# A routed two-expert layer on one core: when the second table of tiles is made, and in what order SP's queue sends its loads

## The chip, the cores and the metric

The kernel runs on one core of a Trainium2 chip. The metric is the device time of one execution in microseconds. Before the change it is 227.08 us, the median of three runs (226.46 to 228.6).

## What is computed

The input `x` is 16 sequences of 128 tokens with 128 features. Two residual blocks follow one another. The first is a linear map with a LoRA mix per sequence, then a gated linear recurrence over time (16 heads of 8), a layer norm and an output projection. The second sends each sequence through one of eight gated layers and then each token through the best two of eight small networks:

```python
x = x + attn(cond(x, cond_8, ...), Wq, Wk, Wv, Wg, Wo, gamma, beta)   # h = a*h + k*v over time, y = q.h
c = cond2(x, cond_8, W_up, W_gate, W_down, ...)                       # one of 8 experts per sequence
logits = einsum('bth,eh->bte', c, router_w)
v, i = top_k(logits, 2)
h1 = gelu(einsum('bth,efh->btef', c, w1) + b1)                        # 8 experts, 128 -> 512
out = einsum('btef,ehf->bteh', h1, w2) + b2                           # 512 -> 128
x = x + sum(out[chosen two] * softmax(v))
```

The kernel computes only the two chosen experts of each token, so it has to sort 4,096 (token, expert) rows by expert while it runs.

## The kernel before, in words

All is fp32 but biases and counts. The 2,048 tokens are worked on in four groups (`g` = 0 to 3) of four sequences. For each group the scan (`scan`, `times_q` on the vector engine DVE, `key_value` on POOL), the layer norm, the residual and the per-sequence expert (`up_gate`, `hidden`, `down`) run, then the router (`best_two` to `place`), which gives every row its place in a DRAM table `routed`, with one region per expert. POOL writes a group's rows there by eight indirect DMAs (`scatter(g)`, counted on `s_scatter[g % 2]`).

Tiles of 128 rows of `routed` are then **jobs**: there are 39, each of one expert. A job's loads are its tile (`load_job`, by SP, 65 KB into one of 12 slots) and its first weight matrix (`load_weights`, 256 KB, by SP or by the activation engine ACT as `act_loads` says, into one of `WEIGHTS` slots). Each load first reads a number from a table into a register. TensorE (PE) does for each job `turn(j)` (a transpose, line 1070), `up(j)` (four 128-wide products, line 1080) and `down_of(j)` (line 1092), in the order `turn(j+1)`, `up(j)`, `down_of(j-2)` (`both(j)`). DVE copies the transposed tile (`row_in`) and weights the result (`row_out`), ACT does the gelu, POOL writes the result rows by an indirect DMA (`put`).

Which tile is a job's, and of which expert, isn't known before the counts are. So the jobs come in three phases, `PHASES`: 0 to 8 from the rows of groups 0 and 1, 9 to 14 (`EARLY` is 15) with the rows of group 2, and 15 to 38 with all rows. For each phase DVE makes a table in four steps of small one-partition instructions: `tiles_of` and `ends_of` (how many whole tiles each expert has), `rows_of` (the table `jrow`, `jwex`; it raises `jobs_ready`), and `hand_out` (what has been given out, for the next phase). The last phase takes partly filled tiles too. Their ends must hold padding, so SP writes eight padding blocks to `routed` (`pad_experts`, line 245) once `pads_ready` is raised, and waits for them and for the scatters of group 3 (lines 346 and 347) before it loads the tile of job 15.

SP sends everything in the order written: four weights, tiles 0 to 8 with weights 4 to 8, then a wait for `jobs_ready` 2 and for group 2's scatters, tiles 9 to 14 with weights 9, 10, 11 and 13 between them (ACT sends 12 and 14), the padding, then tile 15 and so on. A weight load of job `j` waits for `up(j - WEIGHTS)`. `w1j`, the weights' slots, lies in one half of the scan's state buffer, which has room for eight.

Of the kernel before, what the change touches and what calls it, by code (L numbers as in the profile page):

```python
# [33 lines left out]
JOBS = (NT * TOPK + E * (P - 1)) // P  # L34
RING = 3
SLOTS = 4 * RING
WEIGHTS = 2 * RING
SPREAD = 3
NOWHERE = 1 << 20
BUG, BDO, B2O, NBIAS = 0, E * 2 * H2, E * (2 * H2 + P), E * (2 * H2 + 2 * P)  # L40
# [9 lines left out]
PHASES = ((0, 9), (9, 6), (15, JOBS - 15))  # L50
EARLY = PHASES[2][0]
ONE_OUT = 12
# [7 lines left out]
def adaln_attn_ffn_kernel(nc, xT, x_rows, w_first, w_rest, w_spread, w_upgate, w_down, w_down_d, w_1, w_2, small, cond_row, cond_T,  # L60
# [6 lines left out]
    with ExitStack() as ctx:  # L67
# [3 lines left out]
        def sem(name):  # L71
            return ctx.enter_context(nc.semaphore(name))
# [95 lines left out]
        late = state[:, :, :, :].rearrange("p g e t -> p g (e t)")  # L168
        w1j = late[:, 0, 0:WEIGHTS * FF].rearrange("p (r f) -> p r f", r=WEIGHTS)
        y0 = late[:, 1, 0:NT].rearrange("p (g t) -> p g t", g=NG)  # L170
# [22 lines left out]
        S = {n: sem(n) for n in names}  # L193
# [5 lines left out]
        s_ug = [sem(f"s_ug{n}") for n in range(2 * GB)]  # L199
        s_w1j = [sem(f"s_w1j{r}") for r in range(WEIGHTS)]  # L200
        s_y = [sem(f"s_y{i}") for i in range(len(PIECES))]
# [27 lines left out]
        def down_place(j):  # L229

            return (B_XVQ[0] if j < ONE_OUT else (B_Y, B_ROW[0], B_ROW[1])[j % RING])[:, 0:P]
# [15 lines left out]
        def load_weights(eng, j):  # L247
            e = eng.value_load(jwex[0:1, j:j + 1], min_val=0, max_val=E - 1)
            if j >= WEIGHTS:
                eng.wait_ge(S["pe_jh"], j - WEIGHTS + 1)  # L250
            eng.dma_start(w1j[:, j % WEIGHTS, :],
                          w_1[bass.ds(e, 1), :, :].rearrange("e p f -> p (e f)")).then_inc(s_w1j[j % WEIGHTS], 16)

        def act_loads(j):

            return j >= ONE_OUT and j % 2 == 0

        def load_results(eng, k, y):

# [8 lines left out]
        def _(sp):  # L268
# [52 lines left out]
            def load_job(j):  # L321
                row = sp.value_load(jrow[0:1, j:j + 1], min_val=0, max_val=DUMMY + (E - 2) * P)
                if j >= SLOTS:
                    sp.wait_ge(S["res_ready"], j - SLOTS + 1)
                sp.dma_start(jin[:, j % SLOTS, :], routed[bass.ds(row, P), :]).then_inc(s_job[j % SLOTS], 16)
# [9 lines left out]
            for j in range(4, PHASES[1][0]):  # L335
                load_weights(sp, j)
                load_job(j)
            sp.wait_ge(S["jobs_ready"], 2)
            sp.wait_ge(s_scatter[0], 2 * (16 * GB * TOPK))
            for j in range(PHASES[1][0], EARLY):  # L340
                load_job(j)
                if not act_loads(j):
                    load_weights(sp, j)
            pad_experts(sp)
# [95 lines left out]
        def _(act):  # L440
# [157 lines left out]
            for j in range(5, JOBS):  # L598
                gelu(j)
                later = j + WEIGHTS  # L600
                if later == EARLY + 1:
                    act.wait_ge(S["jobs_ready"], 3)
                if later < JOBS and act_loads(later):
                    load_weights(act, later)
# [4 lines left out]
        def _(dve):  # L609
# [82 lines left out]
            def hidden(g, n):  # L692
                bank, r = row_bank(g, n), n
                dve.wait_ge(S["silu_done"], g * GB + n + 1)
                if g < NG - 1:
                    dve.tensor_tensor(hid[:, r, :], silu_sb[:, r, :], bank[:, H2:2 * H2],
                                      ALU.mult).then_inc(S["hid_ready"], 1)
                    return
                dve.scalar_tensor_tensor(gated[:, r, :], silu_sb[:, r, :], 1.0, bank[:, 0:H2],
                                         ALU.add, ALU.mult).then_inc(S["up_gated"], 1)  # L700
                dve.wait_ge(S["up_gated"], n + 1)
                dve.scalar_tensor_tensor(hid[:, r, :], gated[:, r, :], 0.5, bank[:, H2:2 * H2],
                                         ALU.mult, ALU.mult).then_inc(S["hid_ready"], 1)
# [43 lines left out]
            def tiles_of(phase):  # L747

                first, cmp = (1, ALU.is_ge) if phase < 2 else (0, ALU.is_gt)
                link(dve.tensor_tensor(cmp16[:, :, :], cnt[:, :].unsqueeze(2).broadcast_to([1, E, NB]),  # L750
                                       jno[0:1, 1:2, first:first + NB].broadcast_to([1, E, NB]), cmp))
                link(dve.reduce_sum(ctiles[:, :], cmp16[:, :, :], AX_X))
                if phase:
                    link(dve.tensor_tensor(ctiles[:, :], ctiles[:, :], done[:, 0:E], ALU.subtract))
# [10 lines left out]
            def rows_of(phase):  # L765

                first, n = PHASES[phase]
                jx, js, j_row = jex[:, 0:n], jst[:, 0:n], jno[:, 1, 0:n]
                link(dve.tensor_tensor(jge[:, 0:n, :], cends[:, 1:E + 1].unsqueeze(1).broadcast_to([1, n, E]),
                                       jno[:, 0, 0:n].unsqueeze(2).broadcast_to([1, n, E]), ALU.is_le))  # L770
                link(dve.reduce_sum(jx, jge[:, 0:n, :], AX_X))
                link(dve.tensor_tensor(jge[:, 0:n, :], jge[:, 0:n, :], onward[:, :].unsqueeze(1).broadcast_to([1, n, E]), ALU.mult))
                link(dve.reduce_sum(js, jge[:, 0:n, :], AX_X))
                link(dve.tensor_scalar(jwex[:, first:first + n], jx, float(E - 1), None, ALU.min))
                dve.scalar_tensor_tensor(jrow[:, first:first + n], js, first_row[:, :], j_row,
                                         ALU.add, ALU.add).then_inc(S["jobs_ready"], 1)

            def hand_out():

                link(dve.tensor_tensor(done[:, 0:E], done[:, 0:E], taken[:, :], ALU.add))  # L780
                link(dve.tensor_tensor(step_on[:, :], done[:, 1:E + 1], done[:, 0:E], ALU.subtract))
                link(dve.tensor_scalar(step_on[:, :], step_on[:, :], float(P), float(REGION), ALU.mult, ALU.add))
                link(dve.tensor_scalar(first_row[:, :], done[:, 0:1], float(P), None, ALU.mult))

            def row_in(j):
                r = j % SLOTS
                dve.wait_ge(S["pe_jx"], j + 1)
                dve.tensor_copy(jT[:, j % RING, :], J_X[:, 0:P]).then_inc(S["jT_ready"], 1)  # L788
                if j >= SLOTS:
                    dve.wait_ge(s_put[r], 16 * (j // SLOTS))  # L790
                dve.tensor_copy(jidx[:, r:r + 1], jin[:, r, P:P + 1].bitcast(U32)).then_inc(S["idx_ready"], 1)  # L791

            def row_out(j):
                r = j % SLOTS
                dve.wait_ge(S["pe_jo"], j + 1)
                if j >= SLOTS:
                    dve.wait_ge(s_put[r], 16 * (j // SLOTS))
                dve.tensor_scalar(res[:, r, :], down_place(j), jin[:, r, P + 1:ROW], None,  # L798
                                  ALU.mult).then_inc(S["res_ready"], 1)
# [16 lines left out]
            for p in range(NG - 1):  # L816
                g = p + 1
                cut_states(g)
                scan(g, 0)
                scan(g, 1)  # L820
                if p:
                    best_two(p - 1)
                    places_of_best(p - 1)
                    choose(p - 1)
                norm_stats(p)
                times_q(g, 0)
                if p:
                    place(p - 1)
                residual(p)
                scan(g, 2)  # L830
                times_q(g, 1)
                scan(g, 3)
                times_q(g, 2)
                if p == NG - 2:
                    tiles_of(0)
                    ends_of(0)
                hidden(p, 0)
                scan(g, 4)
                hidden(p, 1)
                times_q(g, 3)  # L840
                scan(g, 5)
                if p == NG - 2:
                    rows_of(0)
                    hand_out()
                hidden(p, 2)
                times_q(g, 4)
                scan(g, 6)
                hidden(p, 3)
                times_q(g, 5)
                scan(g, 7)  # L850
                times_q(g, 6)
                times_q(g, 7)
# [8 lines left out]
            row_in(1)  # L861
            residual(g)
            row_in(2)
            tiles_of(1)
            ends_of(1)
            row_in(3)
            row_out(0)
            hidden(g, 0)
            hidden(g, 1)
            row_in(4)  # L870
# [2 lines left out]
            row_in(5)  # L873
            hidden(g, 3)
            row_out(2)
            rows_of(1)
            hand_out()
            best_two(g)
            places_of_best(g)
            choose(g)  # L880
# [4 lines left out]
            dve.tensor_copy(padr[:, :], padf[:, :]).then_inc(S["pads_ready"], 1)  # L885
            row_in(7)
            row_out(4)
            tiles_of(2)
            ends_of(2)
            row_in(8)  # L890
# [333 lines left out]
```

## Time and profile before

| what | value |
|---|---|
| median of three runs | 227.08 us (226.46 to 228.6) |
| the profiled execution | 226.13 us, span 224.2 us |
| PE busy | 181.6 us, 81% of the span |
| DVE busy | 126.5 us, 56% |
| POOL busy | 120.1 us, 54% |
| ACT busy | 91.6 us, 41% |
| mean granted clock of PE | 0.911 |

Times inside the span are in us from its start; the execution takes 1.93 us more than its span. In the trace `x_sb<-routed` is a tile load, `state<-w` a weight load, `routed<-pad` a padding block, `routed<-rows,slot` a scatter, `mixed<-wdd,jidx` a result's put. PE matmuls and weight loads overlap, and the idle time of an engine stands in brackets with what ended it. The granted clock is 1.00 at 2.4 GHz and 0.50 at 1.2 GHz.

### The profile page before, as it was taken

The page shows a single profiled execution, that of the slowest core. Times are in us where ns is not written, and L with a number is a line of the kernel's source. Part 1 is how long each engine was busy: PE and PEld are TensorE (multiplying, and loading weights), DVE is VectorE, ACT ScalarE, POOL GpSimd, SP SyncE. Part 2 cuts the span into 40 slices and gives each one's busy share as a digit, 9 for nine tenths or more (in the row PEclk, how much of TensorE's full clock was granted, in tenths as well). Part 3 has the DMA queues.
Part 4 walks back from the last instruction along what each step waited for, and adds up shares of the span by engine and source line. Part 5 has one row for each costly group of instructions (what it writes and reads, how often), then busy time and mean ns, then how long its engine had stood idle before and what let it go on. Part 6 is the DMA issues. An engine that isn't in the chain of part 4 may idle for free.

```text
span 224.2 us, 5334 instructions
## 1 busy us (share of the span) xinstructions
PE 181.6 (81%) x1322; PEld 148.7 (66%) x1322; DVE 126.5 (56%) x421; ACT 91.6 (41%) x261; POOL 120.1 (54%) x125
## 2 busy tenths in 40 slices
PE   0897899899979943997899998953999999999100
PEld 0342463489349812985799998943999999999100
DVE  0238994789988999798654586310232223332145
ACT  2354403452565252214453374540465646566000
POOL 5024679429887967740267537773155544445500
PEclk9999976999999995599799999996799999999855
DMA  5938289669967992126454147763667677620097
GB/s 135 382 113 236 80 263 337 219 197 287 389 266 220 313 310 79 56 66 187 111 166 130 36 136 204 203 186 106 157 197 229 187 212 226 170 76 29 20 319 242
DMA packets 28585, 41.90 MB, mean 187 GB/s; under 512 B 4195, under 2 KB 13928, under 8 KB 28169
## 3 DMA queue, kind: packets, MB, share of 16 engines
q1 hardware_dynamic: 23200, 32.50, 47.9%
q10 hardware_dynamic: 3020, 4.75, 7.1%
q0 software_dynamic: 2336, 4.31, 5.7%
q8 instruction: 13, 0.21, 0.4%
q14 instruction: 16, 0.13, 0.2%
HBM read 34.18 MB, written 7.82 MB: 187 GB/s over the span
## 4 chain that ended last, share of the span: by engine, by line
PE 64%; DVE 10%; issue 8%; DMA 8%; POOL 5%; ACT 3%; SPq 0%; ACTq 0%; POOLq 0%
PE bank L1080 16%; PE bank L1092 15%; PE bank L964 6%; POOL state L378 3%; PE bank L948 3%; DMA state<-mixed 2%; PE bank L1070 2%; PE bank L980 2%; PE bank L915 2%; DMA state<-v_rows 2%; DMA x_sb<-xT 2%; DVE state L654 2%; PE bank L992 2%; POOL xr L385 2%; DVE prod L661 2%
## 5 line engine op out<-in xcount | busy, mean ns | idle before, releaser
L527 ACT ACTIVATE prod<-bank,small_sb 128x128 f32<-128x128 f32 x156 | 44.5, 368 | 41.7 <-PE bank L1080 41.1
L409 POOL DMA_INDIRECT mixed<-wdd,jidx x39 | 37.8, 969 | 40.0 <-DVE jidx L791 29.0
L1080 PE MATMUL bank<-prod,state 128*128 128x128 f32 x312 | 43.7, 286 | 0.0
L378 POOL TENSOR_TENSOR state<-state,k_sb 128x512 f32<-128x512 f32 x29 | 35.9, 1272 | 13.4 <-DMA state<-v_rows 13.4
L1092 PE MATMUL bank<-w,prod 128*128 x312 | 42.0, 280 | 0.0
L798 DVE TENSOR_SCALAR wdd<-bank,x_sb 128x128 f32<-128x128 f32 x39 | 13.7, 350 | 47.5 <-PE bank L1094 47.4
L1080 PEld LDWEIGHTS bank<-prod,state 128*128 128x128 f32 x312 | 40.3, 202 | 0.1
L1092 PEld LDWEIGHTS bank<-w,prod 128*128 128x128 f32 x312 | 38.8, 196 | 0.0
L654 DVE TENSOR_TENSOR_SCAN state<-bank,state 128x512 f32<-128x512 f32 x32 | 38.6, 1215 | 0.2
L400 POOL DMA_INDIRECT routed<-rows,slot x32 | 31.5, 984 | 11.8 <-issue 8.4
L964 PE MATMUL bank<-x1T,wug 128*128 128x128 f32 x128 | 20.3, 308 | 1.4 <-ACT x1T L481 1.3
L661 DVE TENSOR_TENSOR prod<-state,bank 128x512 f32<-128x512 f32 x32 | 21.0, 669 | 0.0
L964 PEld LDWEIGHTS bank<-x1T,wug 128*128 128x128 f32 x128 | 17.9, 216 | 3.1 <-issue 3.1
L1070 PE MATMUL bank<-small_sb,x_sb 128*128 128x128 f32 x39 | 11.7, 299 | 7.6 <-issue 6.2
L788 DVE COPY prod<-bank 128x128 f32<-128x128 f32 x39 | 11.1, 284 | 10.4 <-PE bank L1070 10.3
L980 PE MATMUL bank<-wd,hid 128*128 x64 | 14.2, 310 | 0.0
L1070 PEld LDWEIGHTS bank<-small_sb,x_sb 128*128 128x128 f32 x39 | 5.8, 148 | 9.8 <-issue 9.4
L948 PE MATMUL bank<-prod,small_sb 128*32 128x512 f32 x64 | 10.3, 731 | 1.6 <-DVE prod L661 1.6
L494 ACT ACTIVATE c_sb<-bank 128x128 f32<-128x128 f32 x16 | 4.4, 277 | 17.2 <-PE bank L986 17.2
L915 PE MATMUL bank<-x_sb,wf 128*128 128x512 f32 x8 | 6.3, 876 | 6.0 <-DMA x_sb<-xT 6.0
L980 PEld LDWEIGHTS bank<-wd,hid 128*128 128x128 f32 x64 | 9.8, 193 | 0.9 <-issue 0.8
L982 PEld LDWEIGHTS bank<-wd,hid 128*128 128x128 f32 x64 | 9.7, 192 | 0.0
(149 smaller groups left out, 242.0 us busy)
## 6 DMA issues: line engine op xcount, KB each, us to landing
state<-v_rows SPq DMA_DIRECT2D x29, 256.0 KB, 5.3
state<-w SPq DMA_DIRECT2D x25, 256.0 KB
wug<-w_upgate SPq DMA_DIRECT2D x16, 256.0 KB, 5.5
state<-w ACTq DMA_DIRECT2D x14, 256.0 KB
x_sb<-routed SPq DMA_DIRECT2D x39, 65.0 KB, 2.3
w<-w SPq DMA_DIRECT2D x1, 2048.0 KB, 9.9
wdd<-w_down_d SPq DMA_DIRECT2D x1, 1024.0 KB, 8.7
v_rows<-v_sb SPq DMA_DIRECT2D x4, 256.0 KB, 2.3
```

Source lines behind the costliest of these rows:

```text
L378: pool.tensor_tensor(state[:, g % 2, e, :], state[:, g % 2, e, :], k_sb[:, grp(g)], ALU.mult).then_inc(S["kv_ready"], 1)
L400: pool.indirect_dma_start(out=routed, out_offset=bass.IndirectOffsetOnAxis(ap=slot[:, g % 2, i, k:k + 1], axis=0), in_=rows[:, g % 2, i, k ...
L409: pool.indirect_dma_start(out=mixed, out_offset=bass.IndirectOffsetOnAxis(ap=jidx[:, r:r + 1], axis=0), in_=res[:, r, :], in_offset=None, ...
L527: last = act.activation(actT[:, r, c * P:(c + 1) * P], up_bank(j)[:, c * P:(c + 1) * P], ACT.Gelu, bias=b1[:, bass.ds(e * FC + c, 1)])
L654: dve.tensor_tensor_scan(st, hka(g)[:, :], st, 0.0, ALU.mult, ALU.add).then_inc(S["scanned"], 1)
L661: dve.tensor_tensor(prod[:, e, :], state[:, g % 2, e, :], xvq(g)[:, :], ALU.mult).then_inc(S["prod_ready"], 1)
L948: last = pe.matmul(B_Y[32 * j:32 * j + 32, :], sel[:, e, :], prod[:, e, :], start=(r == 0), stop=(r == 1))
L964: pe.matmul(bank[:, c * P:(c + 1) * P], wug[:, half * GB + n, c * P:(c + 1) * P], x1T[:, n * P:(n + 1) * P], start=(c == 0), stop=False, s ...
L980: pe.matmul(bank[:, 0:P], hid[:, r, c * P:(c + 1) * P], w_of_c[:, 0:P], start=(c == 0), stop=False, skip_group_check=True)
L1070: pe.transpose(J_X[:, 0:P], jin[:, j % SLOTS, 0:P], ident).then_inc(S["pe_jx"], 1)
L1080: last = pe.matmul(up_bank(j)[:, c * P:(c + 1) * P], w1j[:, j % WEIGHTS, c * P:(c + 1) * P], jT[:, j % RING, :], start=(c == 0), stop=(c = ...
L1092: pe.matmul(down_place(j), actT[:, j % RING, c * P:(c + 1) * P], w2[:, bass.ds(e * (FC * P) + c * P, P)], start=(c == 0), stop=False)
```

## The change

`WEIGHTS` goes from 6 to 8. `rows_of(1)` moves from behind `row_out(2)` to behind `row_out(0)`, ahead of group 3's four `hidden`. `hand_out` of the first phase moves from the scans of group 3 to just ahead of `tiles_of(1)`; that of the second from behind `rows_of(1)` to just ahead of `tiles_of(2)`. SP sends weights 9 and 10 before it waits for group 2's scatters, then tiles 9 to 14 in a row, then weights 11, 12 and 13, then the padding. ACT sends 14, 18, 20 and every even one after it (before: 12, 14, 16, ...), each two jobs sooner in its own order, and waits for `jobs_ready` 2 before weight 14; SP sends the others.

```diff
-WEIGHTS = 2 * RING
+WEIGHTS = 8
...
-            return j >= ONE_OUT and j % 2 == 0
+            return j % 2 == 0 and (j == EARLY - 1 or j >= EARLY + RING)
...
             sp.wait_ge(S["jobs_ready"], 2)
+            for j in range(PHASES[1][0], ONE_OUT - 1):
+                load_weights(sp, j)
             sp.wait_ge(s_scatter[0], 2 * (16 * GB * TOPK))
             for j in range(PHASES[1][0], EARLY):
                 load_job(j)
+            for j in range(ONE_OUT - 1, EARLY):
                 if not act_loads(j):
                     load_weights(sp, j)
             pad_experts(sp)
...
-                if later == EARLY + 1:
+                if later == EARLY - 1:
+                    act.wait_ge(S["jobs_ready"], 2)
+                if later == EARLY + RING:
                     act.wait_ge(S["jobs_ready"], 3)
...
                     rows_of(0)
-                    hand_out()
...
             row_in(2)
+            hand_out()
             tiles_of(1)
             ends_of(1)
             row_in(3)
             row_out(0)
+            rows_of(1)
             hidden(g, 0)
...
             row_out(2)
-            rows_of(1)
-            hand_out()
             best_two(g)
...
             row_in(7)
             row_out(4)
+            hand_out()
             tiles_of(2)
```

The lines below `load_job` are five further down in the changed kernel for DVE (`rows_of` at 774 to 780 instead of 769 to 775); SP's keep their numbers.

SP, from the load of tile 8 on. `x_sb<-routed` is a tile, `state<-w` a weight, `jrow` and `jwex` the tables that are read for them. Before:

```order
L325 DMA x_sb<-routed 128x130
L322 TENSOR_LOAD jrow [waits s_scatter0,jobs_ready]
L322 ISA x2
L325 ISA
L325 DMA x_sb<-routed 128x130
L248 TENSOR_LOAD jwex
L248 ISA x2
L251 ISA
L251 DMA state<-w 128x512
L322 TENSOR_LOAD jrow
```

And in the changed kernel:

```order
L325 DMA x_sb<-routed 128x130
L248 TENSOR_LOAD jwex [waits jobs_ready]
...
L251 DMA state<-w 128x512
L322 TENSOR_LOAD jrow [waits s_scatter0]
L322 ISA x2
L325 ISA
L325 DMA x_sb<-routed 128x130
L322 TENSOR_LOAD jrow
```

The two waits are apart now, with two weight loads between them, and the tiles follow one another.

DVE, from the last step of the second phase's `ends_of`. Before:

```order
L762 SCALAR_TENSOR_TENSOR onward<-taken,step_on 1x8 [waits dve_chain]
L788 COPY prod<-bank 128x128 [waits pe_jx,dve_chain]
L791 COPY jidx<-x_sb 128x1
L798 TENSOR_SCALAR wdd<-bank,x_sb 128x128 [waits pe_jo]
L699 SCALAR_TENSOR_TENSOR gated<-silu_sb,bank 128x256 [waits silu_done]
L702 SCALAR_TENSOR_TENSOR hid<-gated,bank 128x256 [waits up_gated]
```

And in the changed kernel:

```order
L803 TENSOR_SCALAR wdd<-bank,x_sb 128x128 [waits pe_jo]
L774 TENSOR_TENSOR jge<-cends,jno 1x48
L776 TENSOR_REDUCE jex<-jge 1x6 [waits dve_chain]
L777 TENSOR_TENSOR jge<-jge,onward 1x48 [waits dve_chain]
L778 TENSOR_REDUCE jst<-jge 1x6 [waits dve_chain]
L779 TENSOR_SCALAR jwex<-jex 1x6 [waits dve_chain]
L780 SCALAR_TENSOR_TENSOR jrow<-jst,first_row,jno 1x6 [waits dve_chain]
L704 SCALAR_TENSOR_TENSOR gated<-silu_sb,bank 128x256 [waits silu_done]
```

The six steps of `rows_of(1)` stand ahead of the first `hidden` of group 3, where they stood behind the last.

DVE ahead of the third phase's table, in the changed kernel (before, the `wdd` row was followed by the `cmp` row at once):

```order
L803 TENSOR_SCALAR wdd<-bank,x_sb 128x128
L785 TENSOR_TENSOR done<-done,taken 1x8
L786 TENSOR_TENSOR step_on<-done 1x8
L787 TENSOR_SCALAR step_on<-step_on 1x8
L788 TENSOR_SCALAR first_row<-done 1x1
L755 TENSOR_TENSOR cmp<-cnt,jno 1x128
```

The four steps of `hand_out` have moved between `row_out(4)` and `tiles_of(2)`.

## Rows read from the trace of the kernel before

**Rows 1.** The page: busy tenths of PE in 40 slices of 5.6 us.
```profile
PE   0897899899979943997899998953999999999100
```

**Rows 2.** The chain that ended last, in order of time: start, us, what.
```profile
148.56 6.17 issue
154.73 0.45 PE bank L1070
155.18 1.82 PE bank L1080 x8
...
161.64 0.89 PE bank L1080 x8
...
163.60 0.89 PE bank L1080 x8
```

**Rows 3.** SP's own waits in the whole span: us in total, times, longest.
```profile
SPq L339 <- DMA routed<-rows,slot: 6.1, 1, 6.1
...
SPq L322 <- DVE jrow L775: 3.5, 1, 3.5
SPq L347 <- DMA routed<-pad: 2.6, 1, 2.6
```

**Rows 4.** Timeline of SP's issues: start, us (first to last), queue, line, what, how many.
```profile
118.38 0.34 SPq L325 DMA_DIRECT2D x_sb<-routed  x1
129.11 0.34 SPq L325 DMA_DIRECT2D x_sb<-routed  x1
...
140.73 8.72 SPq L245 DMA_DIRECT2D routed<-pad  x8
152.78 0.36 SPq L325 DMA_DIRECT2D x_sb<-routed  x1
153.90 0.36 SPq L251 DMA_DIRECT2D state<-w  x1
155.14 1.44 SPq L325 DMA_DIRECT2D x_sb<-routed  x2
```

**Rows 5.** Timeline of POOL: the last scatter of group 2, the last of group 3.
```profile
121.00 0.97 POOL L400 DMA_INDIRECT routed<-rows,slot  x1 [0.30 <-issue]
...
142.75 0.97 POOL L400 DMA_INDIRECT routed<-rows,slot  x1 [0.30 <-issue]
```

**Rows 6.** Timeline of DVE and PE around the tables (start, us, engine, line, shapes, idle).
```profile
115.16 0.35 DVE L798 TENSOR_SCALAR wdd<-bank,x_sb 128x128 f32<-128x128 f32 x1 [0.57 <-PE bank L1094]
...
128.29 0.15 DVE L780 TENSOR_TENSOR done<-done,taken 1x8 f32<-1x8 f32 x1
...
128.91 0.14 DVE L783 TENSOR_SCALAR first_row<-done 1x1 f32<-1x1 f32 x1
...
135.91 0.35 DVE L798 TENSOR_SCALAR wdd<-bank,x_sb 128x128 f32<-128x128 f32 x1 [0.44 <-PE bank L1094]
...
138.48 0.30 PE L1070 MATMUL bank<-small_sb,x_sb 128*128 128x128 f32 x1 [0.66 <-DVE prod L788]
```

**Rows 7.** Landing of the tile issued at 155.14; landing of all 39 puts.
```profile
DMA to landing us min/median/max: 1.8/1.8/1.8
...
DMA to landing us min/median/max: 2.1/3.2/5.2
```

**Rows 8.** Windows: the columns end with PE's granted clock, DMA share, GB/s.
```profile
105.00:107.00 2.00, 1.71 (x10) 0.37 (x11) 1.64 (x16) 1.16 (x3) 0.00 (x0) 0.67 0.34 82
107.00:109.00 2.00, 2.00 (x10) 2.00 (x11) 0.91 (x6) 0.00 (x0) 0.00 (x0) 0.50 0.25 54
```

**Rows 9.** Windows, the same columns: before PE's pause, in it and after it.
```profile
135.00:137.00 2.00, 2.00 (x21) 1.99 (x20) 1.45 (x7) 1.14 (x4) 1.61 (x2) 1.00 0.91 242
...
151.00:153.00 2.00, 0.00 (x0) 0.00 (x0) 0.00 (x0) 0.00 (x0) 1.39 (x3) 1.00 0.11 37
...
155.00:157.00 2.00, 2.00 (x10) 2.00 (x10) 0.35 (x2) 0.00 (x0) 0.00 (x0) 0.50 0.51 154
...
160.50:161.00 0.50, 0.50 (x7) 0.50 (x6) 0.00 (x0) 0.27 (x2) 0.50 (x1) 1.00 0.74 254
```

## The prediction, made before the changed kernel was run

> **What bounds the kernel now.** I read the slices of the page first. PE is nearly full but for a few places; one lies late, in the 27th and 28th slice (digits 5 and 3), about 146 to 157 us [rows 1]. In the chain of waits that place is 6.17 us long: from 148.56 to 154.73 PE does nothing, and the profile names no engine that it waits for ("issue"), which in this loop means a load [rows 2]. It is the transpose of job 15's tile, the first of the third phase. From there to the end of the job loop, 52 us later, the chain is PE and nothing else, so what is taken from the pause comes off the end.
>
> Then I asked who holds tile 15 back. SP issued it at 152.78, after the last of eight padding blocks had been issued over 8.72 us from 140.73 [rows 4]; SP's own last wait there, 2.6 us, ended on those blocks [rows 3]. The last block was issued at about 140.73 + 8.72 - 0.34 = 149.1, its wait ended at 149.45 + 2.6 = 152.05, so 2.95 us after it, and 0.73 us more went into reading the table and issuing. The tile's landing and PE's start took 154.73 - 152.78 = 1.95.
>
> The other release of tile 15 is group 3's scatters. The last was issued at 142.75. How long one takes to land I read from group 2: SP began to wait at 118.38 + 0.4 = 118.8 (its last issue) and waited 6.1 us, to 124.9 [rows 3, 4]; the last of those scatters was issued at 121.00 [rows 5]. That is 3.9 us. So group 3 is down at 142.75 + 3.9 = 146.65, over 5 us before the padding. The padding is late only because SP is: 129.11 is when its first tile of the second phase goes out [rows 4], held by a table that DVE finished 3.5 us after the scatters were down, at 128.4 [rows 3].
>
> **The change part by part.**
>
> *The table.* Its six steps ended at 128.4; now they follow `row_out(0)`, which ended at 115.5 [rows 6], a little later for the `hand_out` that goes ahead of it; they end near 117.1. SP comes to that wait at 118.8 and no longer waits. Group 3's first `hidden` would start 0.1 to 0.3 us later; PE has other work there (a job and three products) and I cost it at nothing. If that cover were gone it would be at most the 1.4 us of the six steps.
>
> *SP's queue.* Issues stand 1.10 us apart (a pair of tiles, 1.44 - 0.34; 152.78 to 153.90 is 1.12) [rows 4]. New sequence: tile 8 at 118.38, weights 9 and 10 by 120.7, wait for the scatters to 124.9, tile 9 at 124.9 + 0.73 = 125.6, tiles 10 to 14 to 131.1, weights 11, 12, 13 at 132.2, 133.3, 134.4. With eight slots weight 13 needs only `up(5)`, which PE has done well before 134. The padding starts at 135.5 and not 140.73, so 5.2 us sooner. Its last block goes out at 143.9 and is down at 143.9 + 2.95 = 146.8, beside the scatters' 146.65. Tile 15 is issued at 147.5 and PE can have it at 149.45.
>
> *What is late next.* PE comes to it at 148.56 plus its delays. `hand_out` is four steps, 128.29 to 129.05, 0.76 us [rows 6]. The first copy left the scans of group 3, where the last `hidden` waits for ACT anyway: nothing gained. The second copy now stands ahead of `tiles_of(2)`, where DVE is nearly without a gap; 0.44 us of idle ahead of a `row_out` [rows 6] swallows part, and 0.3 us is left. PE already waited 0.66 us for DVE behind this table [rows 6], so those 0.3 us reach PE: it arrives at 148.9 and waits 0.5 us for the tile.
>
> *The clock.* The granted clock was still 1.00 in 151 to 153, was 0.50 (1.2 GHz) in 155 to 157, with PE idle from 148.56 to 154.73, and was full again only at 160.50 [rows 9]. At half clock `up(14)` to `up(16)` took 161.64 - 155.18 = 6.46 us where two jobs take 2 x 1.96 (163.60 - 161.64) = 3.92, and the transpose 0.45 [rows 2] for 0.30 [rows 6]: 2.7 us lost. A pause of 0.5 us leaves no reason for it.
>
> *The supply behind it.* From tile 15 on SP sends tile, weight, tile, weight, tile, weight (15, 16, 17) and only then every other weight. That is 2.2 us or more a job against PE's 1.96, three times: 0.25 x 3. Weight 15 goes out at 148.6, `up(15)` wants it at about 151.9. Its bounds: below, 1.8 us, what the small tile behind a weight took to land [rows 7]; above, 5.2 us, the longest put [rows 7]. I take 3.3, since the tile sent 1.24 us after weight 15 landed 1.8 us after its own issue, 3.0 us after the weight's, and a little crowding comes on top. That gives waits of 0.4 us in all over jobs 15 to 17; at 5.2 it would be about 2.
>
> *The rest* is free: ACT sends two loads less than before, 12 for 14, and has 59% of the span idle; the stretch behind the loop (last puts, results read back, output) is what it was, only earlier.
>
> **The sum.** Gone: 6.17 + 2.7 = 8.87. Come back: 0.3 + 0.5 + 0.4 = 1.2. Net 7.65 us. Against the profiled execution's own 226.13 that is 218.5. That execution stands 0.95 us under the median of the runs shown, so as a median I forecast **219.4 us**, 3.4% faster.
>
> **A rule against it.** The case rests on 2.95 us and 3.9 us for landings into DRAM, and the change puts 16 such writes into the same stretch. The Trainium skill, "DMA: Bandwidth & Descriptors", section on latency and other measured facts, says that access to HBM is 0.2 us on average and 2 us at high load. By that rule each landing could take some 1.8 us more, and the estimate would be 1.8 us higher. Rows here show a load of that kind only in the DMA share of 0.91 before the padding joins [rows 9].
>
> **The rivals.**
>
> *Padding and scatters crowd each other* (0.15). For: the DMA share is 0.91 in 135 to 137, where the padding now begins [rows 9]. Against: SP sent the padding, and POOL scatters, together in 140.73 to 143.7 already, and three weight loads leave that stretch for an earlier one. Price: puts landed in 3.2 us at the median and 5.2 at most [rows 7], so 2.0 us more; the pause is 2.5, which keeps the clock. 218.5 + 2.0 = 220.5, as a median 221.4.
>
> *The clock falls all the same* (0.12). PE was never long idle near 104, and yet the granted clock was 0.67 in 105 to 107 and 0.50 in 107 to 109 [rows 8]. Several short waits in a row near 149 could do that. Price: 1.3 and 2 us of half clock and a little past them, 3.5 to 3.8 us in all, lose half of that, 1.9. 220.4, as a median 221.3.
>
> *The padding wasn't the whole reason* (0.07): something not seen, as weights 15 to 17 landing at their upper bound with both rivals above, leaves most of the pause. Then 2 us or less are won: 225 to 227.5.
>
> *Slower* (0.06). Place: SP's waits ahead of tile 15. Scatters and padding, now fully on top of one another, land so late that tile 15 comes later than today. Landing at 152.05 instead of 146.8, 5.2 us late, restores today's pause with the 0.3 us of `hand_out`, and 227.4 as a median; it needs 2.0 us more, beyond 154, to be over 1% slower, 229.5. No row has a landing near 10 us, hence the small chance.
>
> **How the numbers follow.** The forecast has 0.60, the rivals 0.15, 0.12, 0.07 and 0.06. The forecast's own range is 218 to 221: 1 us down, where the added waits vanish, and up to 1.6 with weights at their upper bound. With the two middle rivals it reaches 222.8 and holds 0.8. About 1%, 2.3 us, is what a measurement can tell from no change. Faster by over 1%: 0.60 + 0.15 + 0.12 = 0.87, of which I leave 0.86; within 1%: 0.08; slower: 0.06.
>
> **What would show it.** Right: `jrow` of the second phase done near 117; SP's wait for it gone; the first padding block near 135.5 and its last near 144; tile 15 issued near 147.5; PE's pause there under 1 us, the granted clock at 1.00 from 110 to the end of the loop; PE's wait behind the third table about 1.0 us. Wrong: scatters or padding that land over 4 us after the last issue; a granted clock of 0.50 near 150; waits of PE for weights 15, 16 or 17 of over 1 us in all; a first `hidden` of group 3 that PE waits for.

## The result, and the profile after

The changed kernel took 225.65 us (median of 20 runs) where the kernel before took 227.12 us. The ratio is **0.9888, interval 0.9854 to 0.9922**: 1.1% faster, about 2.5 us (the medians lie 1.5 us apart). The forecast was 219.4 us, 3.4% faster, with a range of 218 to 221, and to 222.8 with its middle rivals; the sign was right, the size was not. Single runs of either kernel lie several us apart, one of the kernel before took 975.67 us, and the ratios leave disturbed runs out.

Traces are compared by what stands between two events in them, and not by absolute times. The half clock near 106 that every kernel here but one shows lasts 3 to 7 us, and the last scatter of group 2 is issued anywhere from 122.2 to 126.5.

Below, a transfer's **landing** is the time from its issue to the event that tells the waiting engine that it is complete.

The profiled execution of the changed kernel is 224.09 us with a span of 222.2, 2.04 us less than before. The slices of its page, to set beside [rows 1]:

```profile
PE   0897899899979954897889999985899999999100
...
PEclk9999976999999996599799999997999999999955
```

The dip has shrunk from two slices (5 and 3) to one (5, with an 8 beside it). The chain that ended last, as in [rows 2] (line 1075 is 1070 of the kernel before, 1085 is 1080):

```profile
122.38 4.61 DMA routed<-rows,slot
127.72 0.34 SPq L325
...
137.78 0.37 SPq L245
...
145.91 3.84 DMA routed<-pad
150.52 0.36 SPq L325
...
155.03 3.93 DMA x_sb<-routed
159.00 0.33 PE bank L1075
159.33 1.00 PE bank L1085 x8
...
161.41 0.89 PE bank L1085 x8
...
204.68 5.60 issue
```

Around tile 15 it doesn't run through PE as in [rows 2] but through SP: from POOL's last scatter of group 2 (122.38, down 4.61 us later) through SP's 17 issues to the last padding block (145.91, down 3.84 us later), to tile 15 (150.52) and on to tile 17, which took 3.93 us to land. Each of these landings now delays the end.

SP's own waits (total, times, longest; line 350 is 347 of the kernel before), and then PE's own from 120 us on:

```profile
SPq L322 <- DMA routed<-rows,slot: 5.7, 1, 5.7
...
SPq L350 <- DMA routed<-pad: 3.5, 1, 3.5
```

```profile
PE bank L1075 <- issue: 3.1, 1, 3.1
PE bank L1075 <- DMA x_sb<-routed: 0.9, 1, 0.9
PE bank L1075 <- DVE prod L793: 0.5, 2, 0.2
```

SP no longer waits for DVE's second table: the 3.5 us of [rows 3] is gone. For scatters and padding it waits 5.7 and 3.5 us, where it waited 6.1 and 2.6 us. The first of these waits also begins 2.5 us later than before, behind the two weights (121.3 against 118.8), and yet it is hardly shorter. PE's pause went from 6.2 us to 3.1 and not to 0.5. The table itself is where the forecast put it, and the `hidden` behind it still waits for ACT, not for the table (DVE timeline):

```profile
116.99 0.21 DVE L780 SCALAR_TENSOR_TENSOR jrow<-jst,first_row,jno 1x6 int32<-1x6 f32 x1
117.37 0.42 DVE L704 SCALAR_TENSOR_TENSOR gated<-silu_sb,bank 128x256 f32<-128x256 f32 x1 [0.17 <-ACT silu_sb L492]
```

The clock fell all the same, after 3.1 us of pause and with PE at work again (windows: length and PE busy first, at the end granted clock, DMA share, GB/s):

```profile
152.50:153.00 0.50, 0.50 (x5) 0.50 (x5) 0.30 (x2) 0.00 (x0) 0.50 (x1) 1.00 0.96 180
153.00:153.50 0.50, 0.50 (x5) 0.50 (x4) 0.05 (x1) 0.00 (x0) 0.20 (x2) 0.56 0.73 242
...
156.50:157.00 0.50, 0.50 (x6) 0.50 (x6) 0.00 (x0) 0.00 (x0) 0.00 (x0) 1.00 0.67 90
```

### The profile page after: what moved, and what is told of

It reads as the page before. It is cut to its first block, busy times and chain, and to the rows that moved or that the text cites. A ratio compares the mean times of both kernels' runs of the same rounds, so it can differ in the third digit from the quotient of the medians.

```text
span 222.2 us, 5331 instructions
## 1 busy us (share of the span) xinstructions
PE 181.8 (82%) x1322; PEld 147.5 (66%) x1322; DVE 128.0 (58%) x421; ACT 91.9 (41%) x261; POOL 120.1 (54%) x125
## 4 chain that ended last, share of the span: by engine, by line
PE 42%; DVE 14%; DMA 13%; issue 10%; SPq 8%; POOL 7%; ACT 3%; ACTq 1%; POOLq 0%
PE bank L1085 10%; PE bank L1097 9%; PE bank L969 6%; POOL state L381 4%; DVE state L659 4%; DVE prod L666 3%; DMA state<-mixed 3%; POOL routed L403 2%; DMA x_sb<-xT 2%; DMA routed<-rows,slot 2%; SPq L322 2%; DMA x_sb<-routed 2%; DMA routed<-pad 2%; DMA state<-v_rows 2%; PE bank L985 2%
## 5 line engine op out<-in xcount | busy, mean ns | idle before, releaser
L1085 PE MATMUL bank<-prod,state 128*128 128x128 f32 x312 | 42.5, 280 | 0.0
L1085 PEld LDWEIGHTS bank<-prod,state 128*128 128x128 f32 x312 | 39.0, 196 | 0.3
```

What stands on the lines that cost most here:

```text
L1085: last = pe.matmul(up_bank(j)[:, c * P:(c + 1) * P], w1j[:, j % WEIGHTS, c * P:(c + 1) * P], jT[:, j % RING, :], start=(c == 0), stop=(c = ...
```

## The experiments

Twelve runs followed, in three groups; those of a group share one chip and the runs of the kernel before. The changed kernel itself ran again in two of the groups, after_again beside tables_only, no_w9_w10 and warm12, and after_third beside warm12_again, warm104 and act_15_17. It did not run beside queue_only, w9_w10_behind, act_clear and act_11_13. Two questions were open. One: is the late tile 15 a matter of SP's **serial chain** of issues, or of **crowding**, that is, writes landing later because 256 KB weight loads are under way on the same DMA engines? The other: what does the half clock cost?

For the second question I also read one stretch in each trace: from PE's arrival at tile 15 to its last product in the job loop. It took 60.0 us in the kernel before, and 57.1, 58.4 and 56.1 us in the three traces of the changed kernel.

### The changed kernel again (after_again, after_third)

No edit.

> The changed kernel once more, beside the kernel before on the same chip, to see which numbers of its trace repeat. Both theories expect a ratio near 0.989. Crowding theory (small writes to DRAM and small tiles land late because 256 KB weight loads are on the same DMA engines): group 2's scatters land over 4 us after the last issue again (2.6 in the kernel before), tile 15 goes out near 150.5, PE's pause there is 2.5 to 3.5 us. Rival, chance theory (landings differ by themselves from run to run): the landing of those scatters is anywhere between 2.6 and 4.6 us.

> The changed kernel, to stand beside the next three on the same chip: ratio 0.985 to 0.992, PE's pause at tile 15 between 2.5 and 3.6 us, half clock behind it.

Measured: ratios 0.9878 (0.9757 to 0.9999) and 0.9846 (0.977 to 0.9921), medians 224.95 and 224.96 us beside 227.28 and 228.19. PE's pause was 3.5 and 3.0 us. In the first the scatters of group 2 landed 3.76 us after the last issue and the padding 4.69 us after its last:

```profile
122.23 3.76 DMA routed<-rows,slot
...
145.30 4.69 DMA routed<-pad
```

So the result repeats, and in all three traces both landings are longer than the 2.6 and 2.95 us of the kernel before (the third has 3.8 and 4.0). But 3.76 us is under the 4 us that the crowding theory asked for and inside the band of chance: these two runs alone don't settle it.

### DVE's moves alone, SP's alone (tables_only, queue_only)

tables_only is the kernel before with the three moves of `rows_of(1)` and the two `hand_out`, six slots and the old order on SP and ACT. queue_only is the changed kernel with those moves taken back. This is a part of its edit; the two `hand_out` go back to their old places in the same way:

```diff
             row_out(0)
-            rows_of(1)
             hidden(g, 0)
...
             row_out(2)
+            rows_of(1)
+            hand_out()
             best_two(g)
```

> The kernel before with DVE's moves alone (rows_of(1) and both hand_outs), six weight slots and SP's and ACT's old order. Crowding theory: no weight is ahead of the wait for group 2's scatters, so they land 2.6 us after the last issue, tile 9 goes out near 125.7, and the padding starts at 137.5 to 138 since weights 11 and 13 wait for slots: the same as in the changed kernel (137.8). So the ratio is that of the whole change, 0.985 to 0.992, and the new order on SP's queue and the eight slots are worth nothing. Rival (the queue's order and the slots carry the gain): padding from 139 or later, ratio 0.995 or more.

> SP's and ACT's new order and the eight slots with DVE's old order: the second table is finished at 128.4 again. Theory: SP waits for the table, sends eleven loads behind it and starts the padding near 141, as in the kernel before; ratio 0.995 to 1.005. Rival (slots and order carry part of the gain, the 1.0 us of waits for slots goes): padding near 140, ratio 0.990 to 0.995.

tables_only: ratio 0.9937 (0.9892 to 0.9982), median 225.11 beside the changed kernel's 224.95 on the same chip. SP's timeline:

```profile
138.06 8.84 SPq L245 DMA_DIRECT2D routed<-pad  x8
150.41 0.36 SPq L325 DMA_DIRECT2D x_sb<-routed  x1
```

The padding starts 0.3 us from where it starts in the changed kernel, and tile 15 goes out 0.1 us from there. The table alone releases tile 15 as early as the whole change does; PE's pause is 3.7 us, and the stretch to the end of the loop 57.6 us, within the changed kernel's three. The ratio lies between the two bands of the expectation and inside neither. Its interval overlaps that of the changed kernel, so whether the order and the slots add something is not settled; by the middle values it is about half a per cent, nearly half of the gain. queue_only: ratio 1.0049 (1.0011 to 1.0086), PE's pause 6.7 us. Without the early table the new order wins nothing, and costs a little. No run parts the order from the eight slots.

### Weights 9 and 10 left out, and put behind the tiles (no_w9_w10, w9_w10_behind)

```diff
             sp.wait_ge(S["jobs_ready"], 2)
-            for j in range(PHASES[1][0], ONE_OUT - 1):
-                load_weights(sp, j)
             sp.wait_ge(s_scatter[0], 2 * (16 * GB * TOPK))
```

PE's wait counts are lowered to match, and the two jobs use what is in their slots. w9_w10_behind sends both weights behind tile 14, ahead of weight 11.

> The changed kernel without the loads of weights 9 and 10 (jobs 9 and 10 use what is in their slots, so this part of the product is not computed). Crowding theory: group 2's scatters land 2.6 us after the last issue and not 4.6, tile 9 goes out near 125.7 and not 127.7, the padding starts near 135.7, tile 15 goes out near 148.5, PE's pause is about 1 us; ratio 0.975 to 0.982. Chance theory: the scatters land as in the changed kernel, everything as there, ratio 0.987 to 0.991.

> The changed kernel with weights 9 and 10 behind the six tiles of the second phase and not ahead of the wait for group 2's scatters. Crowding theory: those scatters land 2.6 to 3.3 us after the last issue (3.8 and 4.6 with the weights ahead), tile 9 goes out near 126.0, but SP still has five weights to send before the padding, so it starts at 138 and tile 15 goes out as before the move, near 150.5: ratio 0.985 to 0.991, no change. Rival (the two weights ahead of the wait were time won on SP's queue): tile 15 near 152, ratio 0.995.

no_w9_w10: ratio 0.9789 (0.9675 to 0.9903), PE's pause 2.0 us, where about 1 us was expected. w9_w10_behind: 0.9964 (0.9919 to 1.0009), pause 4.3 us. The scatters landed 3.2 and 2.9 us after their last issue. I read the landing as the issue of tile 9 less the 0.73 us that SP takes for it. Over the 13 traces that show it (in queue_only SP is held by the table there) it sorts so:

| weights 9 and 10 | traces | landing of group 2's scatters |
|---|---|---|
| not ahead of them (the kernel before, tables_only, and these two) | 4 | 2.6 to 3.2 us |
| the second sent 2.7 to 2.8 us before the last scatter (act_clear, warm12, warm12_again) | 3 | 2.9 to 3.2 us |
| the second sent 1.4 to 1.6 us before it (the changed kernel three times, act_11_13, act_15_17), or 0.4 us behind it (warm104) | 6 | 3.7 to 4.6 us |

The last group has no value in common with the others. Whether a trace falls in the second or the third row was set by when its scan happened to end, and not by an edit; the edits that take the weights away give the first row. Together they show crowding of 0.5 to 2 us in that place, where chance alone would have mixed the rows.

But the second expectation fell: with the weights behind the tiles the scatters are quick, and nothing is won. The traces show why in the time from group 2's last scatter to the issue of tile 15: 27.8 to 28.5 us in the changed kernel, 26.3 without the two loads, 28.9 with them behind the tiles. Two more issues of 1.1 us stand between the tiles and the padding there, and take what the quick scatters give. The ratio of 0.9964 is nearest to the rival's 0.995. So both theories hold, and two loads cost about 2 us of SP's time whether they crowd the scatters or stand behind them. The ratios are weaker than the traces: the interval of no_w9_w10 contains the changed kernel's 0.9888, and that of w9_w10_behind touches the changed kernel's.

### ACT's weights kept out of the padding's way (act_clear)

```diff
-                if later < JOBS and act_loads(later):
+                if later < JOBS and act_loads(later) and later not in (18, 20):
                     load_weights(act, later)
+                if j == 13:
+                    load_weights(act, 18)
+                    load_weights(act, 20)
```

> The changed kernel with ACT's loads of weights 18 and 20 held back behind gelu 13, so that no weight is under way when the last padding blocks and scatters land. Crowding theory: the last block lands 3.0 us after its issue (3.8 and 4.7 in the changed kernel's two traces), tile 15 goes out near 149.7, ratio 0.982 to 0.986. Rival (the landing of a block doesn't depend on these loads): 3.0 to 4.7 as it comes, ratio 0.987 to 0.991.

Ratio 0.9858 (0.9791 to 0.9925): the middle value is in the crowding theory's band, the interval covers both. The trace tells more (chain of waits):

```profile
147.16 2.16 DMA routed<-pad
...
152.34 4.20 DMA x_sb<-routed
```

The last block lands in 2.16 us, the shortest of all, where the changed kernel's traces have 3.84, 4.69 and 4.0. The next shortest is 2.4 us in queue_only, and there too no weight was sent in the 3 us before the last block. PE's pause for tile 15 falls to 0.4 us, and PE then waits 2.2 us for tile 16, which needs 4.20 us to land: weights 15, 18, 20 and 16 are sent within 1.2 us of it. The half clock comes behind that wait, at 157. The crowd has only been moved, from a wait of SP to one of PE.

### Filler for PE (warm12, warm12_again, warm104)

```diff
+                if j == EARLY:
+                    pe.wait_ge(S["placed"], NG)
+                    for _ in range(12):
+                        pe.matmul(B_W[:, 0:P], ident, wo_c[:, :], start=True, stop=True, skip_group_check=True)
                 pe.wait_ge(s_job[j % SLOTS], 16 * (j // SLOTS) + 16)
```

> The changed kernel with 12 products of 128x128 into a free bank on PE just before it waits for tile 15 (about 2.7 us of filler). If the half clock at 153 to 156.5 comes from the pause, it goes, and with it 1.6 us: ratio 0.980 to 0.984, granted clock 1.00 from 110 to the end of the loop. Rival (the clock falls for another reason, or falls anyway and the filler only delays): ratio 0.987 to 0.992.

> The 12 filler products ahead of the wait for tile 15 once more, with more rounds. Theory (the pause lets the clock fall, and that costs 1.6 us or more): no stretch at half clock between 145 and 165, ratio 0.006 to 0.012 below that of the changed kernel beside it. Rival (what the clock gives, the later start behind the fillers or the crowd of loads takes): within 0.004 of it.

In neither trace is the granted clock below 1.00 between 114 and 200, so it is the pause that lets it fall. But no gain in time was measured: the second gave 0.988 (0.9826 to 0.9934) beside 0.9846 for the changed kernel on the same chip, which is the rival's "within 0.004"; the first has no ratio, its median was 224.67 us of four runs beside 224.95. A gain much smaller than the 0.6% that was expected could hide in these intervals.

The fillers take 2.9 us. Behind them, the trace of the second shows waits of PE for tiles 15, 16 and 17 (PE's timeline):

```profile
155.42 0.33 PE L1079 MATMUL bank<-small_sb,x_sb 128*128 128x128 f32 x1 [0.71 <-DMA x_sb<-routed]
...
158.03 0.33 PE L1079 MATMUL bank<-small_sb,x_sb 128*128 128x128 f32 x1 [0.34 <-DMA x_sb<-routed]
...
161.75 0.33 PE L1079 MATMUL bank<-small_sb,x_sb 128*128 128x128 f32 x1 [1.54 <-DMA x_sb<-routed]
```

In the trace of the first, the only such wait is this one, for tile 18:

```profile
161.25 0.33 PE L1079 MATMUL bank<-small_sb,x_sb 128*128 128x128 f32 x1 [0.54 <-DMA x_sb<-routed]
```

For the tiles behind the 15th that is 1.9 us in one trace and 0.5 us in the other, where the changed kernel's three have 0.9, 1.4 and none. The stretch to the end of the loop, fillers included, took 57.3 and 54.9 us. The first trace fits a gain from the clock, the second one that late tiles took. That half clock and short supply cover one another is argued from the second; with two traces that differ by 2.4 us it is not shown.

warm104 has five such products in PE's wait for the last scan products, in front of `reduce_y(g, 1, False)`. In the kernel before that wait is 1.19 us, ahead of products of 32 columns:

```profile
104.93 1.27 PE L948 MATMUL bank<-prod,small_sb 128*32 128x512 f32 x8 [1.19 <-DVE prod L661]
```

> The changed kernel with five filler products of 128x128 into a free bank in the 1.2 us in which PE waits for the last scan products, near 104. Here the granted clock falls in every trace, for 3 to 7 us from about 106. Theory (PE's idle time there lets it fall): the stretch goes, worth 1.7 to 3.5 us, ratio 0.973 to 0.981. Rival (the narrow products of 32 columns and the waits behind them are enough): the clock falls as before, ratio 0.986 to 0.991.

The clock stayed at 1.00 there, in this trace alone of all fourteen; so, by one trace, idle time of just over 1 us has a part in that fall. The ratio was 0.9844 (0.9764 to 0.9924), as the changed kernel's 0.9846 beside it, and above the 0.973 to 0.981 expected: no gain shown. What took its place I did not find out.

### Weights on ACT's queue (act_11_13, act_15_17)

SP goes from tile 14 straight to the padding; ACT sends 11 behind gelu 4, 12 behind `row_weights`, 13 behind gelu 5:

```diff
-            for j in range(ONE_OUT - 1, EARLY):
-                if not act_loads(j):
-                    load_weights(sp, j)
             pad_experts(sp)
...
             gelu(4)
+            act.wait_ge(S["jobs_ready"], 2)
+            load_weights(act, 11)
...
             row_weights(g)
+            load_weights(act, 12)
...
+                if later == 13:
+                    load_weights(act, 13)
```

> The changed kernel with weights 11, 12 and 13 sent by ACT (behind gelu 4, behind row_weights of group 3, behind gelu 5), so that SP goes from tile 14 straight to the padding. Theory (tile 15 is released by SP's serial run of issues, whatever lands how): the padding starts 3.4 us sooner behind tile 9 than in the changed kernel, tile 15 goes out at 147.5 to 148.5 instead of 150.5, PE's pause is 0.5 to 1.5 us, the half clock behind it mostly goes; ratio 0.965 to 0.975. Crowding rival (three more 256 KB loads on ACT's queue within the scatters of group 3): scatters and padding land over 4.5 us after their issue, pause 2 us or more, ratio 0.98 or more.

Ratio **0.9778 (0.9725 to 0.9831)**, median 221.91 us beside 227.75, twice the gain of the change itself. SP's timeline and the chain of waits:

```profile
127.67 5.84 SPq L325 DMA_DIRECT2D x_sb<-routed  x6
134.47 8.59 SPq L245 DMA_DIRECT2D routed<-pad  x8
146.56 0.36 SPq L325 DMA_DIRECT2D x_sb<-routed  x1
```

```profile
143.07 2.59 DMA routed<-rows,slot
...
148.97 3.54 DMA x_sb<-routed
152.56 0.33 PE bank L1075
```

Tile 9 goes out as in the changed kernel, the padding 3.3 us sooner, tile 15 4.0 us sooner. What releases it now is group 3's last scatter, down 2.59 us after its issue, and the pause is gone: the only load that PE waits for is tile 16, 0.7 us. The clock is at 1.00 from 109 to 204. The crowding rival expected a pause of 2 us or more here, and a ratio of 0.98 or more. So the serial chain is the main term: 3.3 of the 4.0 us are three issues fewer, and the rest is that the padding's landing is no longer the last one waited for. The ratio is just above the band I gave (0.965 to 0.975); the wait for tile 16 is about as much.

act_15_17 adds weights 15, 16, 17 to ACT's queue, behind gelus 9, 10 and 11, and 18 and 20 behind 12 and 13, and waits for `jobs_ready` 3 at `j == 9`.

> The kernel with weights 11 to 13 on ACT's queue, and now also 15, 16 and 17 there (behind gelus 9, 10, 11; 18 and 20 behind 12 and 13), so that SP sends tiles 15 to 18 in a row. Supply theory: tile 16 goes out 1.1 us behind tile 15 and is there when PE wants it; the 0.7 us wait goes, ratio 0.971 to 0.976 against 0.978. Crowding rival: five weights on ACT's queue between 140 and 149 hold up the last scatters and padding blocks, which land 4 us or more after their issue; a pause of 1 to 2 us comes back and the clock may fall, ratio 0.980 to 0.986.

Ratio 0.9698 (0.9626 to 0.9771), median 223.34 us beside 228.19; the interval covers the supply theory's band and not the crowding rival's. The trace shows both at work: no wait for tile 16 (SP sends tiles 15 to 19 in a row), and group 3's scatters land 3.9 us after the last issue where they took 2.59, PE's pause being 1.2 us, with the clock at 1.00 from 114 to 204. SP's wait for them:

```profile
SPq L347 <- DMA routed<-rows,slot: 3.8, 1, 3.8
```

The two stood on different chips and their intervals overlap, so I can't say which is better. PE's stretch from tile 15 to the end of the loop took 52.3 us in act_11_13 and 52.5 in act_15_17. Both beat the kernel before, and both ratios lie below the changed kernel's 0.9888 (0.9854 to 0.9922), though act_11_13 did not stand beside it.

## Why the prediction was wrong

**Right.** What bounds: the pause at tile 15 behind SP's late padding. The table: finished at 117.2 and no longer waited for. SP's pace behind tile 9: the padding began 10.06 us behind it (forecast 9.9; with the old order, in tables_only, 12.0), and the last block came 8.1 us later (forecast 8.4). PE's wait behind the third table was 0.5 us in two parts, not 1.0; `hand_out` there cost next to nothing.

**Wrong.** The steps that failed are the two landings that were carried over from the kernel before, and with them the pause that was to be too short for the clock to fall. The chain leaves PE at the end of the loop at 204.68 here, and in the kernel before at 206.86:

```profile
206.86 5.60 issue
```

So 2.2 us are won where the sum said 7.65 (8.87 less 1.2 is 7.67; the slip doesn't matter). The missing 5.5 us:

*The pause, 2.6 us.* The step "wait for the scatters to 124.9" took an end time from the kernel before, although the change sends 512 KB of weights just ahead of it. It ended at 127.0, 2.1 us later, and all of SP's sequence with it. "Down at 2.95" was 3.84: 0.9 more. A row was also misread: the scatter at 121.00 [rows 5] is the seventh of group 2; this is the eighth, in POOL's timeline of the kernel before:

```profile
122.27 0.97 POOL L400 DMA_INDIRECT routed<-rows,slot  x1 [0.30 <-issue]
```

So a scatter landed in 2.6 us and not 3.9. That erred to the safe side for group 3, but it hid how much the landing of group 2's would grow: from 2.6 to 4.6.

*Clock and supply, 2.5 us.* From `up(14)` to `up(17)` the kernel before took 163.60 - 155.18 = 8.42 us [rows 2], 2.5 more than three jobs at full clock. The changed one took 161.41 - 152.66 = 8.75 (152.66 is the transpose at 152.36 and its 0.30), 2.9 more. The forecast was 0.4. "A pause of 0.5 us leaves no reason for it" was not put to the test: the pause was 3.1 us, and the clock fell. Of the 2.9 us, 0.9 are PE's wait for tile 17, which took 3.93 us to land where I had taken 1.8 to 1.95 for tiles and thought of lateness for weights only; the other 2.0 are mostly the slower products.

*PE's arrival, 0.4 us.* It came to tile 15 at 149.26 and not 148.9, 0.7 us later than before. 0.5 us of that stood already at the first tile's transpose (106.65, before 106.14): the half clock there began about 0.5 us sooner, ahead of anything that the change touches. That part is chance between the two traces.

**The rivals.** I had given crowding 0.15 and the clock 0.12, as alternatives with about 2 us each. Both came, and they belong together: the crowd made the pause longer, and the fillers show that it is the pause that lets the clock fall. The crowding rival had "the pause is 2.5, which keeps the clock"; in no_w9_w10 it fell after 2.0 us, in act_clear after 2.2. As one case of 4 us they would have stood at 222.4 for the profiled execution; 224.09 came. The Trainium skill, "DMA: Bandwidth & Descriptors", section on latency and other measured facts, gives HBM access as 0.2 us on average and 2 us at high load; as an estimate by these figures, each landing would take 1.8 us more. The two landings grew by 2.0 and 0.9 us in the changed kernel's first trace, by 1.1 and 1.7 in its second: the traces agree in direction, and in size for one landing in each. The prediction counted one such addition; the two landings follow one another on the path, so it would have had to count both.

**What moved the gain.** DVE's table alone brings tile 15 as early as the whole change, and by the middle values more than half of the gain (tables_only). The new order on SP starts the padding 1.9 us sooner behind tile 9, and gives 1.6 us of it back ahead of tile 9: weights ahead of the wait held up the scatters, and the three weights that still stood ahead of the padding are the larger cost (act_11_13).

## What to carry to other kernels

When a chain of issues, waits and landings on one queue sets the end, count the issues on it first and move what isn't urgent to another engine's queue; sending the same things in another order on the same queue won nothing that the runs could tell from noise. An end time of a wait from an old trace holds only while the traffic around it stays: price every landing on the path again with what the change sends beside it. Two losses in the same stretch, as half clock and short supply here, may cover one another: don't add them up as gains before each has been taken away by itself.

## What the runs showed of the hardware

- Landings into DRAM of 65 KB blocks and of scatters took 2.2 to 4.7 us, by what else was under way. The last padding block took 2.16 us (act_clear) and 2.4 us (queue_only) when no weight had been sent in the 3 us before it, and 2.95 to 4.69 us in the other traces that show it. A 65 KB tile took 1.8 us behind one weight [rows 7], 3.5 to 4.2 us with two to four 256 KB loads sent close to it, and 5.23 us once, for a later tile in after_again:

```profile
160.84 5.23 DMA x_sb<-routed
```

- SP's issues whose address is read from a table stood 1.10 us apart for 65 KB tiles and for 256 KB weights alike; six tiles took 5.84 us from first to last.
- The granted clock fell to half behind pauses of PE of 2.0 us (no_w9_w10), 2.2 us (act_clear) and 3.0 us or more (the changed kernel and others), with PE at work again in the shorter ones. It stayed at 1.00 behind waits of 1.2 us (act_15_17) and 1.5 us (warm12_again). Near 106 it fell after a wait of 1.2 us ahead of products of 32 columns; five filler products in that wait kept it at full, and twelve did at tile 15. Neither showed a gain in the measured ratio.
